# A four-layer graph kernel: row addresses from compares, degrees from gathered destinations, lists in portions, a feature-major encoder

## The chip, the cores and the metric

The kernel runs on one core of a Trainium2 chip. TensorE (PE) multiplies matrices into PSUM, VectorE (DVE) and ScalarE (ACT) work on the elements, GpSimd (POOL) issues indirect DMAs, SyncE (SP) issues the other DMAs. Each engine has its own stream of instructions and waits on semaphores for the others. The metric is the device time of one execution in microseconds, as the median of several runs.

## The reference

A graph of 3125 nodes with 128 features and 103125 edges, sorted by destination, goes through four layers, each followed by a residual and a layer norm:

```python
edge_index = jnp.stack([src, dst])
x = _layernorm(x + _L0_gnn_ref(x, edge_index, ...))                # encoder, then two GCN layers
x = _layernorm(x + _L1_gnn_ref(x, src, dst, edge_weight, ...))     # weighted mean of neighbours
x = _layernorm(x + _L2_gnn_ref(x, edge_index, edge_attr_16, ...))  # five layers with edge attributes
x = _layernorm(x + _L3_gnn_ref(x, edge_index, edge_attr_16, ...))  # sum over edges of (xW)[src] * ew
```

The part that this case turns on is the start of the first layer and the in-degree:

```python
deg = jax.ops.segment_sum(jnp.ones(row.shape[0], jnp.float32), col, num_segments=n)   # with self loops
h = jax.nn.relu(x @ W_enc + b_enc)
h = (h - bn_mean) * jax.lax.rsqrt(bn_var + BN_EPS) * bn_gamma + bn_beta
h = _gcn_conv(h, row, col, norm, W1, b1, n)
```

## The kernel before

Nodes are kept in 25 tiles of 128. The program has a preparation, which ends where the "pair loop" begins, and then the layers. The pair loop (L711, L1107, L1380) builds the adjacency matrix `A8` in fp8 from lists: for each node up to 64 slots (`SLOTS`) with the number of the source of each incoming edge, and its weight. All later sums over edges, but the last, are products with `A8` or with matrices made from the same lists. The last layer gathers rows of a table (L503).

There is no planner. Every engine's order is the order of its code; semaphores (`wait_ge`, `then_inc`) set what waits for what. On VectorE the helper `link` lets the engine wait until the instruction just issued is done.

The preparation goes like this. SyncE loads constants, then the destinations and sources by unit (`pos_i`, 101 rows of 1024 edges), two shifted copies of the destinations (`dst_p`, `dst_n`) for a check that they ascend, then x and all weights (L355 to L383). It then writes a table `rows_d` to DRAM, whose row r holds the sources and weights of the edges from 64r to 64r+127 (L392 to L400).

VectorE turns the destinations to float (L554), and TensorE turns them so that a partition has an edge (L1236). Then comes the histogram: for each of 101 units VectorE compares the node numbers of a window of 76 with the destinations of 8 x 128 edges (L578), and TensorE sums the one-hots (L1246). VectorE puts the windows together into one row of in-degrees (L593, L596), TensorE turns that row into columns with 25 products (L1254), two more products give sums over partitions (L1263, L1264), and VectorE makes the offset of each node's first edge by a prefix sum in five doublings (L624, L625). The offset divided by 64 is the row address (L631), its remainder says where in the 128 gathered slots the node's edges begin.

GpSimd waits for the addresses (`rows_ready`) and for the table, and gathers 25 times 128 rows, one per node (L511). Meanwhile the encoder runs node-major: TensorE turns a tile of x (L1300), multiplies it by `W_enc` (L1282) and adds the bias with a second product (L1284), and ScalarE takes the relu (L1018). VectorE then applies batch norm and the degree's root to all of T (L653 to L655), makes masks from offset and degree (L661 to L663), and from the gathered rows the lists `flat`: low 7 bits, high bits and a weight in three bfloat16 parts (L665 to L682). TensorE turns the lists (L1353), ScalarE copies them (L1071), and the pair loop starts with VectorE's one-hots (L707, L708).

## Time and profile before

| | |
|---|---|
| median of 3 runs | 3050.4 us (3049.07 to 3056.45) |
| profiled execution, its time | 3049.74 us |
| its span in the trace | 3047.4 us |
| mean granted clock of TensorE | 0.76 |
| busy: PE / PEld / DVE / ACT / POOL | 2420.3 / 1816.1 / 1380.2 / 654.4 / 807.6 us |
| first product of the pair loop | at 200.58 us |
| first gather by row address | at 116.10 us |

PE is the matmuls, PEld the weight loads beside them, SPq the queue of SyncE. A row of a timeline has the start in us, the length in us, engine, line of the kernel, operation, output and inputs, shape and count, and in square brackets the idle time of the engine just before and what ended it. A row of the view by stretches has the stretch, its length, the busy time of each engine with its count of instructions, the granted clock of TensorE as a share of 2.4 GHz, the mean busy share of the DMA engines and GB/s. A row by line has the shapes, the count, the busy us and the mean ns of one.

### The profile page before, as it was taken

The numbers are of one execution on the slowest core, as the hardware profiler recorded it, in microseconds if no ns is written. First come the engines' busy times: TensorE is split into PE (matmuls) and PEld (weight loads), VectorE is DVE, ScalarE is ACT, GpSimd is POOL, SyncE is SP. The second block draws the span as 40 slices with busy tenths as digits, with TensorE's granted clock in tenths as the row PEclk, the third lists the DMA queues.
The fourth block names the chain that finished last, engine by engine and source line by source line (L and its number), as shares of the span: only waits on it lengthen the run. The fifth ranks groups of instructions, "written<-read, shape, count | busy, mean of one in ns | idle before, by whom it ended". The sixth has DMA issues, their size and how long they took to land.

```text
span 3047.4 us, 61400 instructions
## 1 busy us (share of the span) xinstructions
PE 2420.3 (79%) x23968; PEld 1816.1 (60%) x23968; DVE 1380.2 (45%) x2793; ACT 654.4 (21%) x1485; POOL 807.6 (27%) x837
## 2 busy tenths in 40 slices
PE   6848889986988887999999999767765656677774
PEld 4636654444777776964555554467665556666764
DVE  8488864688789997960000010222222222222224
ACT  0124448201577774001110120100000000000000
POOL 0300000000000000000000000077777777777773
PEclk8555569998689998999999999855568786555555
DMA  3300000256000000200000000122222222222221
GB/s 90 44 28 0 0 14 1 79 177 109 3 4 4 4 3 7 58 28 1 1 1 1 1 1 1 30 59 57 59 58 58 58 57 58 59 58 58 59 58 43
DMA packets 98832, 113.21 MB, mean 37 GB/s; under 512 B 35812, under 2 KB 70153, under 8 KB 98395
## 3 DMA queue, kind: packets, MB, share of 16 engines
q0 software_dynamic: 27056, 56.28, 7.2%
q1 hardware_dynamic: 71598, 54.25, 6.7%
q8 instruction: 149, 2.44, 0.4%
q14 instruction: 29, 0.24, 0.0%
HBM read 104.84 MB, written 7.27 MB: 37 GB/s over the span
## 4 chain that ended last, share of the span: by engine, by line
PE 43%; POOL 23%; issue 16%; DVE 13%; DMA 2%; DVEq 1%; ACT 0%; POOLq 0%; SPq 0%; ACTq 0%
POOL quick_big L503 23%; PE quick_ps L1331 22%; PE quick_ps L1464 4%; PE quick_ps L1282 3%; PE quick_ps L1380 3%; DVE quick_hot_high L865 3%; PE quick_ps L1369 3%; PE quick_ps L1401 2%; PE quick_ps L1289 2%; DVE quick_hot_high L708 1%; PE quick_ps L1284 1%; DMA quick_big<-quick_low 1%; DVE quick_big L578 1%; DVE quick_hot_high L692 1%; PE quick_ps L1246 1%
## 5 line engine op out<-in xcount | busy, mean ns | idle before, releaser
L503 POOL DMA_INDIRECT quick_big<-quick_table,quick_idx x808 | 783.5, 970 | 2070.6 <-DVE quick_idx L958 1824.5
L1502 PE MATMUL quick_ps<-quick_big 128*128 128x128 f32 x1616 | 383.3, 411 | 324.2 <-DVE quick_big L970 288.4
L1502 PEld LDWEIGHTS quick_ps<-quick_big 128*128 128x128 f32 x1616 | 327.2, 301 | 378.4 <-DVE quick_big L970 314.8
L1331 PE MATMUL quick_ps<-quick_A,quick_T 128*128 128x512 fp8e4 (+1 forms) x2625 | 533.5, 359 | 15.4 <-DVE quick_T L737 15.4
L1331 PEld LDWEIGHTS quick_ps<-quick_A,quick_T 128*128 128x128 bf16 x2625 | 224.8, 99 | 266.2 <-issue 34.2
L1508 PEld LDWEIGHTS quick_ps<-quick_big 128*128 128x128 f32 x1616 | 335.2, 315 | 0.0
L1508 PE MATMUL quick_ps<-quick_big 128*128 128x76 f32 x1616 | 333.5, 395 | 0.0
L966 DVE COPY quick_idx<-quick_src_e 128x8 int32 (+1 forms) x98 | 16.9, 172 | 578.9 <-DMA quick_big<-quick_table,quick_idx 578.9
L970 DVE TENSOR_TENSOR quick_big<-quick_big,quick_ps 128x512 f32<-128x512 f32 x202 | 138.9, 688 | 230.6 <-PE quick_ps L1502 212.1
L1199 ACT COPY quick_big<-quick_ps 128x128 f32<-128x128 f32 x101 | 26.9, 266 | 1005.1 <-PE quick_ps L1496 1005.1
L578 DVE TENSOR_TENSOR quick_big<-quick_const,quick_rel_e 128x608 f32<-128x608 f32 (+1 forms) x303 | 231.0, 788 | 2.7 <-PE quick_ps L1246 1.4
L1369 PE MATMUL quick_ps<-quick_hot_high,quick_hot_low 64*128 64x25 bf16 x9600 | 154.9, 173 | 90.2 <-DVE quick_hot_high L865 73.3
L1380 PE MATMUL quick_ps<-quick_hot_high,quick_hot_low 128*128 128x50 bf16 x1600 | 185.2, 275 | 36.0 <-DVE quick_hot_high L708 28.2
L1331 PE MATMUL quick_ps<-quick_A,quick_big 128*128 128x512 fp8e4 (+1 forms) x1050 | 205.5, 357 | 0.0
L1369 PEld LDWEIGHTS quick_ps<-quick_hot_high,quick_hot_low 64*128 64x128 bf16 x9600 | 137.2, 95 | 112.9 <-issue 86.3
L1380 PEld LDWEIGHTS quick_ps<-quick_hot_high,quick_hot_low 128*128 128x128 bf16 x1600 | 149.5, 149 | 71.8 <-issue 67.2
L687 DVE TENSOR_TENSOR quick_hot_low<-quick_iota_b,quick_T 128x768 bf16<-128x768 bf16 x200 | 189.9, 950 | 0.1
L1401 PE MATMUL quick_ps<-quick_big,quick_T 128*128 128x128 f32 x1250 | 182.9, 306 | 0.0
L1010 ACT COPY quick_PTc<-quick_ps 128x512 f32<-128x512 f32 (+1 forms) x70 | 38.0, 542 | 659.9 <-PE quick_ps L1331 648.5
L1401 PEld LDWEIGHTS quick_ps<-quick_big,quick_T 128*128 128x128 f32 x1250 | 166.4, 214 | 7.4 <-issue 5.3
L1093 ACT ACTIVATE quick_T<-quick_iota_b,quick_T 128x128 bf16<-128x128 bf16 x400 | 139.0, 395 | 122.8 <-PE quick_ps L1369 112.3
L1331 PEld LDWEIGHTS quick_ps<-quick_A,quick_big 128*128 128x128 bf16 x1050 | 92.3, 99 | 108.8 <-issue 6.8
(197 smaller groups left out, 2415.0 us busy)
## 6 DMA issues: line engine op xcount, KB each, us to landing
quick_big<-quick_low SPq DMA_DIRECT2D x101, 256.0 KB, 3.8
quick_big<-quick_table,quick_idx POOLq DMA_INDIRECT x808, 2.5
quick_big<-in_edge_attr_dram SPq DMA_DIRECT2D x200, 64.0 KB, 1.8
quick_wlist<-quick_big SPq DMA_DIRECT2D x1, 2080.0 KB, 6.8
quick_T<-quick_wlist SPq DMA_DIRECT2D x1, 2080.0 KB, 16.4
quick_table<-quick_T SPq DMA_DIRECT2D x6, 256.0 KB, 2.2
out_dram<-quick_X SPq DMA_DIRECT2D x1, 1536.0 KB
quick_big<-in_dst_dram SPq DMA_DIRECT2D x2, 402.5 KB
```

Source lines behind the costliest of these rows:

```text
L503: pool.indirect_dma_start(out=out_of(r, t), out_offset=None, in_=table[:, :], in_offset=bass.IndirectOffsetOnAxis(ap=idx[:, r, t:t + 1], a ...
L578: return tt(to, iota[:, 0:WIN].unsqueeze(1).broadcast_to([P, U, WIN]), wide(rel_e[:, bass.ds(u * U, U)], WIN), ALU.is_equal)
L687: return tt(hot_low[:, b, 0:n_c * P].rearrange("p (c l) -> p c l", c=n_c), iota_b[:, :].unsqueeze(1).broadcast_to([P, n_c, P]), wide(lists ...
L970: tt(sl, sl, ps[:, 7, :].rearrange("p (t f) -> p t f", t=4), ALU.mult).then_inc(msg_ready, 1)
L1093: ins = act.activation(squares[:, c * P:(c + 1) * P], iota_b[:, :], ACT.Square, bias=minus_low[:, bass.ds(m * ca + c, 1)])
L1331: ins = mm(p_bank(k)[:, 0:wide_n], parts[:, j, part, :], A8[:, j, c * P:c * P + wide_n], start=(j == 0 and part == 0), stop=(j == NT - 1 a ...
L1369: ins = mm(ps[:, 4 + 2 * g + h, at:at + NT], hot_low[sl, b, c * P:(c + 1) * P], hot_high[sl, b, part, c * NT:(c + 1) * NT], start=(n_p == ...
L1380: ins = mm(ps[:, 4 + r, c * 2 * NT:(c + 1) * 2 * NT], low[:, c, :], high[:, c, :], start=True, stop=True)
L1401: ins = mm(p_bank(k0 + par)[:, i * P:(i + 1) * P], T[:, j, :], AW[:, 2 * par + i, j, :], start=False, stop=False, skip_group_check=True)
L1464: ins = mm(ps[0:EK + 1, b, bass.ds(col, WIN)], eas[:, r, t, :], hot_d[:, r, t, :], start=False, stop=False, skip_group_check=True)
L1502: ins = mm(ps[:, 7, t * P:(t + 1) * P], ea_t[:, r, :], EWB[:, 4 * h + t, :], start=True, stop=True)
L1508: ins = mm(ps[:, b, bass.ds(col, WIN)], G[:, r, t, :], hot_d[:, r, t, :], start=False, stop=False, skip_group_check=True)
```

## The change

**Addresses.** The block r of 64 edges ends at edge 64r+63. Since destinations ascend, the row in which node n's edges begin is the number of blocks whose last destination is less than n. VectorE compares 3200 node numbers (`iota_n`) with the last destination of a block in each of the 101 units at once, for the 16 blocks of a unit one after another, three buffers; TensorE sums each `past` over the units with 25 one-column products into one column per tile. Histogram, its turn and the prefix sum are gone.

**Degrees.** The table's rows have a third pair of columns, the destinations (1536 bytes for 1024), so that a slot belongs to the node where the gathered destination equals its number. That compare is the mask, and its sum is the in-degree. `dst_p` and `dst_n` are gone; the check that destinations ascend is made on the rows by unit, and the windows of later stages are checked against their unit's first and last destination.

**Portions.** VectorE makes masks and lists for 6, 5, 5, 5 and 4 tiles, each behind its own semaphore; TensorE's turns take the first 16 tiles of all five lists, then the rest.

**Encoder.** `W_enc` is now the stationary side, one product of 512 columns per chunk; the output has features on partitions, so that bias and batch norm are per-partition scalars of two ScalarE activations. TensorE turns it back, ScalarE copies it, VectorE multiplies by the degree's root.

**Order of loads.** SyncE writes the table ahead of x and the weights.

On VectorE, from the start to the gather's release. The names: `quick_T` holds the destinations as floats, `quick_A` the numbers and the compares' outputs (and later the gathered rows), `quick_row_i` the addresses. Before, the first rows are

```order
L554 CAST quick_T<-quick_big 101x1024 [waits quick_dve_done,quick_pos_in]
L556 CAST quick_T<-quick_big 101x1024 [waits quick_dve_done]
L558 TENSOR_SCALAR quick_big<-quick_big 101x1024 [waits quick_dve_done]
L559 CAST quick_big<-quick_big 101x1024 [waits quick_dve_done]
L570 TENSOR_TENSOR quick_rel_e<-quick_ps,quick_dis_e 128x4x101 [waits quick_dve_done,quick_pos_turned]
L570 TENSOR_TENSOR quick_rel_e<-quick_ps,quick_dis_e 128x4x101
L573 CAST quick_src_e<-quick_ps 128x4x101 [waits quick_pos_turned]
L573 CAST quick_src_e<-quick_ps 128x4x101
L585 UNCONDITIONAL_BRANCH [waits quick_dve_done]
```

and now

```order
L565 TENSOR_TENSOR quick_A<-quick_const 128x3200 [waits quick_dve_done,quick_const_in]
L567 TENSOR_SCALAR quick_node_id<-quick_const 128x25
L569 CAST quick_T<-quick_big 101x1024 [waits quick_dst_in]
L575 TENSOR_SCALAR quick_A<-quick_A,quick_T 101x3200 [waits quick_dve_done]
L575 TENSOR_SCALAR quick_A<-quick_A,quick_T 101x3200 x2
L575 TENSOR_SCALAR quick_A<-quick_A,quick_T 101x3200 [waits quick_past_used] x13
L577 CAST quick_T<-quick_big 101x1024 [waits quick_src_in]
L580 CAST quick_row_i<-quick_ps 128x25 [waits quick_dve_done,quick_past_used]
L584 TENSOR_SCALAR quick_vec<-quick_vec 128x1 [waits quick_dve_done,quick_loaded]
L595 TENSOR_TENSOR quick_rel_e<-quick_ps,quick_dis_e 128x4x101 [waits quick_dve_done,quick_pos_turned]
```

The wait is for the destinations alone; the compares stand where the mask, the low row and the turned tables stood, and these come behind the wait on the loads.

On SyncE, from the first destinations to x (`quick_rows` is the table in DRAM, `quick_X` the nodes' features). Before:

```order
L355 DMA quick_big<-in_dst_dram 100x1024 [waits quick_filled]
L355 DMA quick_big<-in_dst_dram 1x725
L355 DMA quick_big<-in_src_dram 100x1024
L355 DMA quick_big<-in_src_dram 1x725
L355 DMA quick_big<-in_dst_dram 128x805
L355 DMA quick_big<-in_dst_dram 85x1
L355 DMA quick_big<-in_dst_dram 128x805
L355 DMA quick_big<-in_dst_dram 84x1
L355 DMA quick_X<-in_x_dram 128x24x128
```

and now

```order
L361 DMA quick_rows<-in_src_dram 1611x64 [waits quick_pads_in]
L361 DMA quick_rows<-in_src_dram 1610x64
L361 DMA quick_rows<-in_src_dram 7x3 x2
L361 DMA quick_rows<-in_edge_weight_dram 1611x64
L361 DMA quick_rows<-in_edge_weight_dram 1610x64
L361 DMA quick_rows<-in_edge_weight_dram 7x3 x2
L361 DMA quick_rows<-in_dst_dram 1611x64
L361 DMA quick_rows<-in_dst_dram 1610x64
L361 DMA quick_rows<-in_dst_dram 7x3 x2
L361 DMA quick_big<-in_dst_dram 99x1
L361 DMA quick_big<-in_dst_dram 1x1
L361 DMA quick_dis_e<-in_c_base_dram 128x808
```

The twelve pieces of the table, and three small loads behind them, stand between the sources and x; x and all weights follow as before.

The core of the diff:

```diff
+BLOCKS = U * P // SLOTS
+LIST_TILES = [(0, 6), (6, 5), (11, 5), (16, 5), (21, NT - 21)]
...
+        iota_n = work[:, 5 * NT * P:6 * NT * P]
+        past = work[0:NU, 3 * NT * P:3 * NT * P + 3 * NP // 2].bitcast(BF16).rearrange("p (b n) -> p b n", b=3)
...
@@ gpsimd
-            pool.wait_ge(table_in, 8 * 16)
-            for j in range(NT):
-                pool.indirect_dma_start(out=RAW[:, j, :], out_offset=None, in_=rows_d[:, :],
-                                        in_offset=bass.IndirectOffsetOnAxis(ap=row_i[:, 1, j:j + 1], axis=0)
-                                        ).then_inc(lists_in, 16)
+            pool.wait_ge(table_in, 12 * 16)
+            for r, (c, w) in enumerate(LIST_TILES):
+                for j in range(c, c + w):
+                    pool.indirect_dma_start(out=RAW[:, j, :], out_offset=None, in_=rows_d[:, :],
+                                            in_offset=bass.IndirectOffsetOnAxis(ap=row_i[:, j:j + 1], axis=0)
+                                            ).then_inc(lists_in[r], 16)
@@ vector
+            link(tt(iota_n.rearrange("p (j c) -> p j c", j=NT), iota.unsqueeze(1).broadcast_to([P, NT, P]),
+                    wide(tile_base, P), ALU.add), False)
+            v.wait_ge(dst_in, 32)
             link(v.tensor_copy(pos_f[:, 1, :], pos_i[:, 1, :]))
             v.sem_inc(pos_ready, 1)
+            for i in range(BLOCKS):
+                if i >= 3:
+                    v.wait_ge(past_used, i - 2)
+                last = i * SLOTS + SLOTS - 1
+                ts(past[:, i % 3, :], iota_n[0:NU, :], pos_f[:, 1, last:last + 1], None, ALU.is_gt).then_inc(past_ready, 1)
+            v.wait_ge(src_in, 5 * 16)
             link(v.tensor_copy(pos_f[:, 0, :], pos_i[:, 0, :]))
             v.sem_inc(pos_ready, 1)
+            v.wait_ge(past_used, BLOCKS)
+            link(v.tensor_copy(row_i[:, :], ps[:, 0, 0:NT]))
+            v.sem_inc(rows_ready, 1)
+            v.wait_ge(loaded, LOADED[0] * 16)
...
+            def in_list(c, w):
+                sl = slice(c, c + w)
+                link(tt(M1[:, sl, :], RAW[:, sl, 4 * SLOTS:6 * SLOTS], wide(node_id[:, sl], P), ALU.is_equal))
+                link(v.tensor_reduce(deg[:, DEG_IN, sl], M1[:, sl, :], AX.X, ALU.add), False)
+
+            def list_of(c, w):
+                sl = slice(c, c + w)
+                one, two = M2[:, sl, 0:SLOTS], M2[:, sl, SLOTS:2 * SLOTS]
+                link(v.scalar_tensor_tensor(out=M2[:, sl, :], in0=RAW[:, sl, 0:2 * SLOTS], scalar=1.0, in1=M1[:, sl, :],
+                                            op0=ALU.add, op1=ALU.mult))
+                link(tt(one, one, two, ALU.add))
...
+            for r, (c, w) in enumerate(LIST_TILES):
+                v.wait_ge(lists_in[r], 16 * w)
+                in_list(c, w)
...
+                list_of(c, w)
+                if c + w in (16, NT):
+                    v.sem_inc(flat_ready, 1)
...
-            link(tt(T[:, :, :], T[:, :, :], bn[:, 1:2, :].broadcast_to([P, NT, P]), ALU.mult))
-            link(tt(T[:, :, :], T[:, :, :], bn[:, 2:3, :].broadcast_to([P, NT, P]), ALU.add))
             link(tt(T[:, :, :], T[:, :, :], wide(deg[:, DIS, :], P), ALU.mult))
@@ scalar
+                    act.activation(to, z_bank(k)[:, 0:w * P], ACT.Relu, bias=vec[:, 4:5]).then_inc(z_free_act, 1)
+                    act.wait_ge(*z_taken(k))
+                    act.activation(to, to, ACT.Identity, scale=vec[:, 7:8], bias=vec[:, 8:9]).then_inc(enc_ready, 1)
@@ tensor
+            for i in range(BLOCKS):
+                pe.wait_ge(past_ready, i + 1)
+                for j in range(NT):
+                    ins = mm(ps[:, 0, j:j + 1], past[:, i % 3, j * P:(j + 1) * P], ones_b[0:NU, :],
+                             start=False, stop=False, skip_group_check=True)
+                ins.then_inc(past_used, 1)
...
+            pe.wait_ge(loaded, LOADED[0] * 16)
+            pe.wait_ge(rows_ready, 1)
...
+                if st == "enc":
+                    mm(z_bank(k)[:, 0:w * P], W[:, 0, :], PTc[:, slot[k], 0:w * P], start=True, stop=True).then_inc(z_ready, 1)
+                    return
```

## Rows read from the trace of the kernel before

**Rows 1.** The page's chain that ended last: shares of the span by line.

```profile
POOL quick_big L503 23%; PE quick_ps L1331 22%; PE quick_ps L1464 4%; PE quick_ps L1282 3%; PE quick_ps L1380 3%; DVE quick_hot_high L865 3%; PE quick_ps L1369 3%; PE quick_ps L1401 2%; PE quick_ps L1289 2%; DVE quick_hot_high L708 1%; PE quick_ps L1284 1%; DMA quick_big<-quick_low 1%; DVE quick_big L578 1%; DVE quick_hot_high L692 1%; PE quick_ps L1246 1%
```

**Rows 2.** Timeline of TensorE, 80 to 330 us: the degrees' turn, first pair products.

```profile
95.87 10.82 PE L1254 MATMUL quick_ps<-quick_const,quick_big 1*128 1x1 f32 x50 [4.79 <-DVEq L598]
...
200.58 1.70 PE L1380 MATMUL quick_ps<-quick_hot_high,quick_hot_low 128*128 128x50 bf16 x16 [1.71 <-ACT quick_big L1071]
```

**Rows 3.** Busy time by stretches: histogram, encoder and gather, pair loop.

```profile
20.00:91.00 71.00, 57.80 (x811) 40.09 (x808) 69.11 (x99) 0.00 (x0) 0.00 (x0) 0.76 0.16 38
...
109.00:148.00 39.00, 38.45 (x126) 27.69 (x125) 6.31 (x31) 7.54 (x15) 23.83 (x25) 0.54 0.62 82
...
200.00:250.00 50.00, 41.63 (x362) 33.86 (x363) 41.51 (x89) 22.59 (x46) 0.00 (x0) 0.50 0.10 43
```

**Rows 4.** Timeline of GpSimd: first and last of 25 gathers.

```profile
116.10 1.08 POOL L511 DMA_INDIRECT quick_A<-quick_rows,quick_row_i  x1 [115.64 <-DVEq L649]
...
146.29 0.95 POOL L511 DMA_INDIRECT quick_A<-quick_rows,quick_row_i  x1 [0.30 <-issue]
```

**Rows 5.** Timeline of VectorE, 0 to 330 us.

```profile
10.76 0.69 DVE L554 CAST quick_T<-quick_big 101x1024 f32<-101x1024 int32 x1 [6.53 <-DMA quick_big<-in_src_dram]
...
12.44 0.70 DVE L558 TENSOR_SCALAR quick_big<-quick_big 101x1024 int32<-101x1024 int32 x1
...
16.00 1.59 DVE L573 CAST quick_src_e<-quick_ps 128x404 int32<-128x404 f32 x2
...
147.80 3.49 DVE L653 TENSOR_TENSOR quick_T<-quick_T,quick_big 128x3200 f32<-128x3200 f32 x1 [32.04 <-ACT quick_T L1018]
...
158.50 3.49 DVE L661 TENSOR_TENSOR quick_A<-quick_const,quick_offs 128x3200 f32<-128x3200 f32 x1 [0.15 <-DVE quick_T L655]
...
161.91 3.48 DVE L662 TENSOR_TENSOR quick_A<-quick_const,quick_offs 128x3200 f32<-128x3200 f32 x1
...
168.95 3.49 DVE L665 SCALAR_TENSOR_TENSOR quick_A<-quick_A 128x3200 f32<-128x3200 int32 x1
...
172.48 1.82 DVE L667 TENSOR_TENSOR quick_A<-quick_A 128x1600 f32<-128x1600 f32 x1
...
174.34 1.02 DVE L668 TENSOR_SCALAR quick_A<-quick_A 128x1600 int32<-128x1600 f32 x1
...
194.69 0.39 DVE L698 MEMSET quick_A<- 128x400 int32 x1 [0.27 <-DVE quick_T L682]
...
196.41 0.69 DVE L707 TENSOR_TENSOR quick_hot_low<-quick_big 128x1024 bf16<-128x1024 bf16 x1 [0.33 <-DVE quick_big L700]
...
203.87 0.69 DVE L707 TENSOR_TENSOR quick_hot_low<-quick_big 128x1024 bf16<-128x1024 bf16 x1 [0.35 <-PE quick_ps L1380]
```

**Rows 6.** Timeline of SyncE's queue: destinations, x, last vector, table of sources, of weights.

```profile
4.32 0.63 SPq L355 DMA_DIRECT2D quick_big<-in_dst_dram  x2
...
7.93 8.41 SPq L355 DMA_DIRECT2D quick_X<-in_x_dram  x2
...
24.52 0.43 SPq L355 DMA_DIRECT2D quick_big<-in_L_gnn_bn_var_dram  x1
...
35.92 5.34 SPq L355 DMA_DIRECT2D quick_rows<-in_src_dram  x4
...
41.30 5.68 SPq L355 DMA_DIRECT2D quick_rows<-in_edge_weight_dram  x4
```

**Rows 7.** VectorE by line and shape: three casts to bfloat16.

```profile
L679 DVE CAST quick_T<-quick_A 128x1600 bf16<-128x1600 f32 x1 | 1.8, 1819 | 0.0
...
L604 DVE CAST quick_iota_b<-quick_const 128x128 bf16<-128x128 f32 x1 | 0.2, 216 | 0.0
...
L720 DVE CAST quick_big<-quick_dis_e 128x808 bf16<-128x808 int32 x1 | 0.6, 581 | 0.0
```

**Rows 8.** Timeline of TensorE, 640 to 650 us: eight look-ups.

```profile
640.21 0.36 PE L1310 MATMUL quick_ps<-quick_deg_b,quick_hot_low 128*128 128x25 bf16 x8 [0.35 <-DVE quick_hot_low L764]
```

**Rows 9.** The table's tile: time from issue to landing of its gathers.

```profile
DMA to landing us min/median/max: 2.6/7.6/16.0
```

More of the change, by code:

```diff
@@ L108, in sem @@
             return sems.enter_context(nc.semaphore("quick_" + name))
-        const = sb("const", [P, 4 * P + 1 + 2 * NT])
-        own_row = const[:, 4 * P:4 * P + 1]
-        iota_pair = const[:, 4 * P + 1:]
-        ident, ones, iota, below = (const[:, i * P:(i + 1) * P] for i in range(4))
+        const = sb("const", [P, 3 * P + 1 + 3 * NT])
+        own_row = const[:, 3 * P:3 * P + 1]
+        iota_pair = const[:, 3 * P + 1:3 * P + 1 + 2 * NT]
+        tile_base = const[:, 3 * P + 1 + 2 * NT:]
+        ident, ones, iota = (const[:, i * P:(i + 1) * P] for i in range(3))
         A8 = sb("A8", [P, NT, NP], FP8)
@@ L231, in quick_program @@
         rows_ready = sem("rows_ready")
-        lists_in = sem("lists_in")
+        lists_in = [sem(f"lists_in{r}") for r in range(len(LIST_TILES))]
         flat_ready = sem("flat_ready")
@@ new lines, in _ @@
+            v.sem_inc(set_up, 1)
+            link(tt(less[:, 0:U * P - 1], dst_u[:, 1:U * P], dst_u[:, 0:U * P - 1], ALU.is_lt), False)
+            link(v.tensor_copy(unit_at[0:NU, 0:1], next_i))
+            link(tt(less[:, U * P - 1:U * P], unit_at[0:NU, 0:1], dst_u[:, U * P - 1:U * P], ALU.is_lt))
+            link(v.tensor_reduce(flags[0:NU, 0:1], less[:, :], AX.X, ALU.max), False)
+            link(ts(unit_at[:, 1:2], own_row, float(USTEP), float(-WOFF), ALU.mult, ALU.add))
+            link(ts(unit_at[:, 2:3], unit_at[:, 1:2], float(WIN), None, ALU.add))
@@ L799, in stats_of @@
                 link(ins, False)
-            roots = [2]
+            roots = [3]
             def norm(out_t):
@@ L1058, in mid, with back @@
                 act.copy(T3[:, sl, 1, :], T[:, sl, :]).then_inc(mid_ready, 1)
-            roots = [0]
+            roots = [1]
             act.sem_inc(grp_free, 2)
-            root_of()
-            stage("enc")
+            act.wait_ge(root_asked, 1)
+            act.activation(vec[:, 6:7], vec[:, 5:6], ACT.Sqrt).then_inc(root_done, 1)
+            act.wait_ge(set_up, BN)
+            def back(m):
+                c, w = CHUNKS[m]
+                act.wait_ge(back_ready, m + 1)
+                act.copy(T[:, c:c + w, :].rearrange("p t f -> p (t f)"), ps[:, 6 + m % 2, 0:w * P]).then_inc(back_taken, 1)
+            for k in range(len(CHUNKS)):
+                move(k)
+                if k:
+                    take(k - 1)
+                if k == 2:
+                    act.wait_ge(set_up, CHECKED)
+                if k > 1:
+                    back(k - 2)
+            take(len(CHUNKS) - 1)
+            back(len(CHUNKS) - 2)
+            back(len(CHUNKS) - 1)
             act.wait_ge(low_row_out, 16)
             for m in range(10):
-                k, half = m // 2, m % 2
+                half, k = m // 5, m % 5
+                if m == 5:
+                    root_of()
                 w = (8 if half == 0 else PAIRS - 8) * P
@@ L1343, in stage, with back @@
                 product(ks[-1])
-            stage("enc", lambda k: turn(k, X))
+            def back(m):
+                pe.wait_ge(enc_ready, m + 1)
+                if m >= 2:
+                    pe.wait_ge(back_taken, m - 1)
+                for i in range(CHUNKS[m][1]):
+                    ins = pe.transpose(ps[:, 6 + m % 2, i * P:(i + 1) * P], enc_t[:, m % 2, i * P:(i + 1) * P], ident)
+                ins.then_inc(back_ready, 1)
+            for k in range(len(CHUNKS)):
+                turn(k, X)
+                if k == 0:
+                    turn_weights()
+                else:
+                    product(k - 1)
+                if k > 1:
+                    back(k - 2)
+            product(len(CHUNKS) - 1)
+            back(len(CHUNKS) - 2)
+            back(len(CHUNKS) - 1)
+            pe.wait_ge(set_up, WEIGHTS)
+            pe.wait_ge(set_up, IDENT)
+            pe.wait_ge(back_taken, len(CHUNKS))
             for m in range(10):
-                k, half = m // 2, m % 2
-                if m in (0, 4):
-                    pe.wait_ge(flat_ready, 1 + m // 4)
+                half, k = m // 5, m % 5
+                if k == 0:
+                    pe.wait_ge(flat_ready, 1 + half)
                 if m >= 4:
```

333 lines of the change are left out of this document (143 added, 190 removed).

## The prediction

> **What bounds the kernel now.** I read the chain that ended last first: its largest shares are the row gather and the adjacency products of the later stages [rows 1], which the change leaves as they are. What it rewrites lies ahead of the pair loop, whose first product starts at 200.58 us [rows 2]. So the question is how much earlier that one product can start; everything behind it then moves along.
>
> The table by stretches and the timelines show what those 200 us are. From 20 to 91 us VectorE builds one-hot windows for the degree histogram, 69.11 of 71 us busy [rows 3]. TensorE then turns the counts with 25 products, 10.82 us from 95.87 [rows 2]. The gather by row address starts at 116.10 [rows 4]. VectorE waits 32.04 us for the encoder and works without a gap to speak of from 147.80 to the first one-hots of the pair loop at 196.41: batch norm, masks, lists [rows 5]. The first product comes 4.2 us after that, since TensorE and ScalarE still turn and copy the last lists.
>
> **The change, part by part.** I build a new timetable from zero and compare its start of the pair loop with 200.58.
>
> *Destinations.* Now SyncE issues the destinations at 4.32 and VectorE can cast at 10.76, because it waits for the sources and two constants as well [rows 5, 6]. New: fewer memsets stand ahead (issue about 3.5), and the wait is for destinations alone. I take the same 5 us from issue: 8.5, and 0.69 for the cast: 9.2. Building the numbers 0 to 3199 (one add of 3200, as 3.49 us [rows 5]) lies in that wait, from about 4.4 to 8.
>
> *Sixteen compares.* 3200 numbers against one column, float32 in, bfloat16 out; no row shows this form. Bounds: the cast of 1600 took 1.82 us (one element at a time, so 3.49 for 3200), the casts of 128 and of 808 took 0.216 and 0.581, which is 0.537 ns an element and 1.87 us for 3200 [rows 7]. Source and target of the 1.82 us cast are cut differently (25 pieces of 64 against one run of 1600); in the other two both are unbroken, as here. I take 1.87. Instructions without a wait between them start 0.08 us closer than they last (158.50 and 161.91, 3.49 each [rows 5]), so 1.8 a compare and 28.8 for 16.
> The Trainium skill ("VectorE: DVE Perf Modes", section "Mode 2×_2P — use both read ports for one tensor") says that a single-source operation on SBUF runs two float32 elements a cycle if the outermost sizes of source and target are both even or equal. By that rule it is 1.87 as well; by the one-at-a-time row, 3.49. The trace's three casts agree with the rule (25 against 1600 is slow).
>
> *Four hundred products beside them*, 25 per compare, one column each. The look-ups, also with new 128x128 bfloat16 weights each, are 8 in 0.36 us [rows 8]: 1.1 us for 25, less than a compare even if a lower clock doubles part of it. So VectorE paces. The upper bound is the float32 turn, 10.82 us for 25 [rows 2].
> The Trainium skill ("TensorE: Matmul & The Clock Gate", section "LDWEIGHTS (loading the stationary operand)") gives columns / 1.2 ns for a weight load, 107 ns here. By that 25 products take an estimated 2.7 us and TensorE paces; the look-ups' 0.36 us for 8 contradicts it.
>
> *Gather start.* 9.2 + 28.8, then 1.3 for the last block's products, the source cast and the row numbers: 39.3, where it is 116.10 now. The prefix sum, the histogram copies and their turn are gone. The table must be in by then: SyncE took 5.4 us for four source pieces (35.92 to 41.30) [rows 6]; three sets from about 8.5 (after the zero rows have landed) end at 25, landed at 28. Covered by 11 us.
>
> *Constants.* The price of putting the table first: the loads of x and weights, issued from 7.93 to 24.95 now [rows 6], follow it. 25 + 1.2 for three new small ones + 17 + 0.8 for the vectors = 44, landed at 46. VectorE waits for them right after the row numbers, so it idles from 39 to 46, and everything queued behind it waits too: the encoder's batch-norm vector, and with it ScalarE and TensorE. Bounds: 40 (no wait) and 56 (if the loads double in length against the gather).
>
> *VectorE between that and the lists.* The mask, the low row and the two turned tables, 12.44 to 17.59 now [rows 5], 5.2; batch-norm vector, weight copies, order checks over 1024 elements and flags, some 25 short instructions, about 6.6: 58. The first six tiles of the gather have landed long before: 39.3 + 5 x 1.258 (the interval in [rows 4]) + 0.95 + up to 7.6 = 54.
>
> *Lists in five portions.* An instruction that waits for the one before costs n/0.96 + 190 ns (1600 elements, 172.48 to 174.34 [rows 5]); with two elements at a time, half the slope (1600 in 1.02). A portion has 4 such of 128 per tile, 4 of 64, 4 casts of 64, and 3 at the double rate of 64. For five tiles: 4 x 0.857 + 8 x 0.523 + 3 x 0.357 = 8.7; six 9.1; four 7.0, and 0.7 for degrees: 42.8. That is more than the 25.5 us between 168.95 and 194.4 now: a compare and a sum over 3200 are new (7.0), and 60 more fixed parts. But two masks (7.0) and their product (3.5), which stood ahead of it, are gone. Gather portions arrive every 6.3 us and are used every 8.7, so VectorE paces here too: 58 + 42.8 = 100.8.
>
> *Then* inverse and roots 1.1, one multiplication of 3200 at 3.5 (of three; the other two became ScalarE's activations), and the 2.0 from 194.4 to 196.41: first one-hots at 107.4, first product 0.95 later, 108.3. The last turns (25, and five copies, under 5 us) and ScalarE's root are hidden behind those 6.6 us. The encoder, with VectorE's two multiplications (7.0) gone from the path, has from 51 to 84 for seven chunks, and nothing needs it before 84.
>
> *What may be late.* Gather rows are 1.5 times as long. The landing was 2.6 to 16.0 us [rows 9], with the table of roots, which is now later, moving beside it. The last portion is needed at 94 and issued by 70.5, so 24 us hide that.
>
> **Sum.** 200.58 - 108.3 = 92.3 us. The profiled execution took 3049.74, 0.7 below the median of the runs (3050.4). 3049.7 - 92.3 = 2957, with 0.7 for the median 2958.
>
> **Rivals.**
> 1. *Compares one at a time*, 3.41 apart. For: the row of 1.82 for 1600. Then the gather starts at 65.5, its first portion is in 10.5 us later (7.2 to issue, 3.3 to land, near the least of [rows 9]) at 76, the lists end at 118.8, the pair loop starts at 126.3: 74.3 us, 2976. The constants' wait disappears in it, which is why 26 us cost only 18.
> 2. *Products pace the blocks*, at the 1.70 us for 16 of the pair loop's [rows 2], 2.66 for 25. Gather at 55, portion in at 65.5, pair loop at 115.8: 84.8 us, 2965. Against: the look-ups [rows 8].
> 3. *TensorE at the upper clock level in the pair loop.* It runs at 0.50, the 1.2 GHz level, throughout [rows 3], and VectorE waits 0.35 for it every two batches [rows 5]; without that wait 100 x 0.35 = 35 us more, at most: about 2925 to 2950. Against: TensorE again idles before the loop, as it does now at 0.50.
> 4. *Slower: the one-column products cost what the float32 turn costs*, 10.82 a block, on the path to the row numbers. 16 x 10.82 = 173, gather at 183, portion in at 194, lists until 236, pair loop at 244: 43 us more, 3093. The point from which it decides is where the pair loop starts at 200.58 again: gather at 140, so 8.1 us a block, 0.33 a product; the turn has 0.43, the look-ups 0.045.
> 5. *The new checks of the input send the work to the general program*, many times as long. Nothing speaks for it; the bounds checked are those of the windows used before.
>
> **How the numbers follow.** Forecast 0.75, its own range 2948 to 2968, from the two bounds of the constants' wait. Rival 1 0.11, rival 2 0.07, rival 3 0.04, rival 4 0.02, rival 5 under 0.01. The range 2944 to 2977 takes in the forecast and rivals 1 and 2, and leaves out 3, 4 and the outer tails. A change under 0.3% (9 us) can't be told from none here. All but rivals 4 and 5 are faster by far more: 0.97 faster, 0.01 within, 0.02 slower.
>
> **What would show it.** In the new profile: compares of 3200 at about 1.87 us, starting 1.8 apart; TensorE done with a block before the next; the first indirect DMA near 39; a wait of VectorE on loads of some 7 us behind the row numbers; portions of 8.7 us with no wait on the gather; the first pair product near 108, and from there each stage as long as before. Wrong would be: blocks paced by TensorE, a wait on a list portion, or a pair loop of another length than now.

## The result and the profile after

The changed kernel takes 2981.4 us, median of 4 runs (2978.5 to 2985.4), beside 3049.7 for the kernel before: a ratio of 0.978, 95% interval 0.976 to 0.979. It is faster, but by 68 us where 92 were forecast; 2981 lies outside the range of 2944 to 2977. Its profiled execution took 2978.8, with a span of 2976.6.

The preparation came out as the timetable had it. VectorE's timeline of the changed kernel (start, length, line, tiles, shapes, count, and the idle time before with what ended it), answering to [rows 5]:

```profile
8.62 0.69 DVE L569 CAST quick_T<-quick_big 101x1024 f32<-101x1024 int32 x1
9.45 28.82 DVE L575 TENSOR_SCALAR quick_A<-quick_A,quick_T 101x3200 bf16<-101x3200 f32 x16 [0.15 <-DVE quick_T L569]
...
39.19 0.19 DVE L580 CAST quick_row_i<-quick_ps 128x25 int32<-128x25 f32 x1 [0.32 <-PE quick_ps L1260]
42.79 0.15 DVE L584 TENSOR_SCALAR quick_vec<-quick_vec 128x1 f32<-128x1 f32 x1 [3.41 <-DMA quick_vec<-in_L_gnn_b_enc_dram]
...
55.14 0.96 DVE L633 TENSOR_TENSOR quick_A<-quick_A,quick_node_id 128x768 f32<-128x768 int32 x1
...
59.38 0.36 DVE L644 CAST quick_T<-quick_A 128x384 bf16<-128x384 int32 x1
...
68.17 0.49 DVE L644 CAST quick_T<-quick_A 128x320 bf16<-128x320 int32 x1
...
97.82 0.42 DVE L652 TENSOR_TENSOR quick_T<-quick_A,quick_T 128x256 bf16<-128x256 f32 x1
...
104.98 0.69 DVE L707 TENSOR_TENSOR quick_hot_low<-quick_big 128x1024 bf16<-128x1024 bf16 x1 [0.35 <-DVE quick_big L700]
```

Sixteen compares in 28.82 us, a wait for the loads behind the row numbers, lists from 55.14 to 98.2 without a wait on the gather, one-hots at 104.98. TensorE's sums and the first pair product, answering to [rows 2]:

```profile
13.19 0.83 PE L1260 MATMUL quick_ps<-quick_ones_b,quick_A 101*128 101x1 bf16 x25 [0.97 <-DVE quick_A L575]
...
106.09 1.82 PE L1421 MATMUL quick_ps<-quick_hot_high,quick_hot_low 128*128 128x50 bf16 x16 [4.88 <-DVE quick_hot_high L708]
```

TensorE does a block in 0.83 us and then waits 0.97 for VectorE. The pair loop starts at 106.09 instead of 200.58. GpSimd's first and last gather, answering to [rows 4], the landing of its rows ([rows 9]), and SyncE's table and x ([rows 6]):

```profile
39.72 1.08 POOL L519 DMA_INDIRECT quick_A<-quick_rows,quick_row_i  x1 [39.27 <-DVEq L581]
...
73.14 0.94 POOL L519 DMA_INDIRECT quick_A<-quick_rows,quick_row_i  x1 [0.30 <-issue]
```

```profile
DMA to landing us min/median/max: 2.9/3.4/6.5
```

```profile
18.94 5.94 SPq L361 DMA_DIRECT2D quick_rows<-in_dst_dram  x4
...
26.31 4.99 SPq L361 DMA_DIRECT2D quick_X<-in_x_dram  x2
```

The same stretches of 71 and 50 us as in [rows 3] (length, busy time of PE, PEld, DVE, ACT and POOL, granted clock, DMA share, GB/s): in the first the histogram has given way to compares and lists, in the second, the pair loop, nothing has changed.

```profile
20.00:91.00 71.00, 33.09 (x402) 24.43 (x402) 63.75 (x102) 20.59 (x34) 27.06 (x25) 0.83 0.45 124
...
106.00:156.00 50.00, 39.24 (x347) 32.35 (x348) 40.10 (x87) 21.58 (x43) 0.00 (x0) 0.50 0.10 43
```

So 94.5 us are won at the first pair product, where the forecast had 92.3, and part is lost behind it. Stage by stage (from VectorE's and GpSimd's first and last instructions in the two profiles): ahead of the first one-hots 91.4 won, pair loop 221.6 and 221.3 us long, first two layers 329.2 and 325.6, loop over the weighted lists 448.2 and 465.4, edge layers 776.3 and 776.4, last gather 1028.6 and 1034.6, end 47.0 and 48.3. The sum of the differences is the 70.8 us between the spans. The largest loss is the loop over the weighted lists, the weighted mean of the third layer. VectorE's high one-hots of that loop in the kernel before and in the changed one (count, shortest, median and longest in ns, first and last start):

```profile
L692 DVE TENSOR_TENSOR quick_hot_high<-quick_iota_b,quick_T x200: 354/358/369, 747.2 to 1195.5; 128x200 bf16<-128x200 bf16 x100
```

```profile
L692 DVE TENSOR_TENSOR quick_hot_high<-quick_iota_b,quick_T x200: 353/358/369, 651.9 to 1117.3; 128x200 bf16<-128x200 bf16 x100
```

The same 200 instructions of the same length are spread over 17 us more. By the view of stretches TensorE has the same products in it, at another clock and with more idle time, before and after:

```profile
747.00:1196.00 449.00, 371.67 (x10871) 331.45 (x10872) 388.49 (x666) 319.48 (x816) 0.00 (x0) 0.84 0.01 3
```

```profile
652.00:1118.00 466.00, 376.27 (x10873) 334.88 (x10874) 388.88 (x666) 319.54 (x816) 0.00 (x0) 0.81 0.01 3
```

No line of this loop was edited. What differs is seen where TensorE jumps back to the loop's start, four times. TensorE there, the kernel before:

```profile
1005.24 0.71 PE L1415 MATMUL quick_ps<-quick_W,quick_PTc 128*128 128x128 f32 x4
1009.23 1.47 PE L1369 MATMUL quick_ps<-quick_hot_high,quick_hot_low 64*128 64x25 bf16 x96 [3.27 <-issue]
1010.62 0.60 PE L1219 MATMUL quick_ps<-quick_zero_b 1*128 1x512 bf16 x1
```

and the changed one, with VectorE's last one-hot ahead of it:

```profile
774.64 0.71 PE L1456 MATMUL quick_ps<-quick_W,quick_PTc 128*128 128x128 f32 x4
...
776.35 0.78 DVE L865 TENSOR_TENSOR quick_hot_high<-quick_hot_high,quick_T 128x600 bf16<-128x600 bf16 x1
...
779.77 0.92 PE L1410 MATMUL quick_ps<-quick_hot_high,quick_hot_low 64*128 64x25 bf16 x55 [4.42 <-DVE quick_hot_high L865]
...
782.36 0.75 PE L1410 MATMUL quick_ps<-quick_hot_high,quick_hot_low 64*128 64x25 bf16 x41 [1.67 <-issue]
```

Before, one wait of 3.27 us and then 96 products in one go; now a wait of 4.42, put down to VectorE, which had been done 2.6 us earlier, then 55 products, a second wait of 1.67 for nothing that the profile shows, and the other 41. Waits of which no engine is the cause pointed at TensorE's own code. Its packets, in the stretch from 652 to 1118 us (packets, MB, share of 16 engines' span):

```profile
q8 instruction: 95, 1.56, 1.4%
```

A packet is a piece of an engine's code that the DMA engines bring: 95 of 16 KB in 466 us. Between two jumps the trace has 1746 products and as many weight loads, some 3500 instructions; in that time 15 packets come in the kernel before and 16 in the changed one, and 13 or 14 in the same stretch of e9 below, which has the same products and no jump. So the loop's code is loaded again in each iteration, and one or two packets more come with each jump. At the jump shown two of them run side by side, started 0.0 and 0.5 us after the start of the last product and 1.9 and 1.8 us long; in the kernel before one starts 1.9 us ahead of the start of the last product, one 0.5 behind it, 1.2 us each.

The Trainium skill ("Runtime: NRT & Kernel Launch", section "Instruction fetch mechanics") says that an engine streams its code in blocks of 16 KB, 256 instructions, ahead in order only; that TensorE's store is 2048 instructions; and that a taken branch to a target outside the current window of two blocks stops the engine until the target's block is there. The body of this loop, some 3500 instructions, is longer than either; the trace agrees, with a wait at each jump and 15 or 16 packets in each iteration. How many instructions TensorE holds no run here shows.

### The profile page after: what moved, and what is told of

It is laid out like the page before. It is cut to its first block, busy times and chain, and to the rows that moved or that the text cites. A ratio compares the mean times of both kernels' runs of the same rounds, so it can differ in the third digit from the quotient of the medians.

```text
span 2976.6 us, 59789 instructions
## 1 busy us (share of the span) xinstructions
PE 2382.0 (80%) x23439; PEld 1797.5 (60%) x23439; DVE 1325.0 (45%) x2740; ACT 662.4 (22%) x1499; POOL 817.0 (27%) x837
## 4 chain that ended last, share of the span: by engine, by line
PE 42%; POOL 25%; issue 15%; DVE 13%; DVEq 2%; DMA 1%; SPq 1%; another core or an unknown queue 0%; POOLq 0%; ACT 0%; ACTq 0%
POOL quick_big L510 25%; PE quick_ps L1351 22%; PE quick_ps L1505 4%; PE quick_ps L1421 3%; DVE quick_hot_high L865 3%; PE quick_ps L1410 3%; PE quick_ps L1302 3%; PE quick_ps L1442 3%; PE quick_ps L1309 2%; DVE quick_hot_high L708 1%; SPq L361 1%; DVE quick_hot_high L692 1%; DVE quick_X L811 1%; DVE quick_hot_low L764 1%; PE quick_ps L1304 1%
## 5 line engine op out<-in xcount | busy, mean ns | idle before, releaser
L1543 PE MATMUL quick_ps<-quick_big 128*128 128x128 f32 x1616 | 409.2, 433 | 285.2 <-DVE quick_big L970 249.4
L1543 PEld LDWEIGHTS quick_ps<-quick_big 128*128 128x128 f32 x1616 | 350.6, 320 | 344.6 <-DVE quick_big L970 278.2
L1549 PEld LDWEIGHTS quick_ps<-quick_big 128*128 128x128 f32 x1616 | 350.6, 328 | 0.0
L1549 PE MATMUL quick_ps<-quick_big 128*128 128x76 f32 x1616 | 350.2, 410 | 0.0
L681 DVE TENSOR_TENSOR quick_big<-quick_const,quick_rel_e 128x608 f32<-128x608 f32 x202 | 160.1, 793 | 0.1
L1351 PEld LDWEIGHTS quick_ps<-quick_A,quick_big 128*128 128x128 bf16 x1050 | 92.3, 99 | 108.8 <-issue 7.0
```

The costliest lines, as they stand in the source:

```text
L681: return tt(to, iota[:, 0:WIN].unsqueeze(1).broadcast_to([P, U, WIN]), wide(rel_e[:, bass.ds(u * U, U)], WIN), ALU.is_equal)
L1351: ins = mm(p_bank(k)[:, 0:wide_n], parts[:, j, part, :], A8[:, j, c * P:c * P + wide_n], start=(j == 0 and part == 0), stop=(j == NT - 1 a ...
L1543: ins = mm(ps[:, 7, t * P:(t + 1) * P], ea_t[:, r, :], EWB[:, 4 * h + t, :], start=True, stop=True)
L1549: ins = mm(ps[:, b, bass.ds(col, WIN)], G[:, r, t, :], hot_d[:, r, t, :], start=False, stop=False, skip_group_check=True)
```

## The experiments

Theory A: the change removed and added TensorE code ahead of the loop, so the loop stands elsewhere against the packets; that was all it said ahead of e1 to e4. From e5 on it says how: the packet that holds the jump's target (the target's packet) has few instructions left behind the target, and a second wait follows when they are done. Rival B: the loop is met by the clock control at another time. Rival C: scatter. All runs, with the ratio to the kernel before on the same chip, the loop's length in the profile, and how many products follow a jump until the second wait:

| run | median us | ratio (95%) | loop us | second wait at product |
|---|---|---|---|---|
| before | 3049.7 | | 448.2 | none |
| changed | 2981.4 | 0.978 (0.976-0.979) | 465.4 | 55 |
| e1 changed, +246 instructions | 2974.7 | 0.976 (0.972-0.979) | 460.4 | 60 |
| e2 changed, +128 | 2967.3 | 0.972 (0.969-0.976) | 449.2 | none |
| e3 before, +12 | 3053.8 | 1.001 (0.999-1.003) | 449.0 | none |
| e4 changed, delayed | 2983.1 | 0.978 (0.974-0.981) | 460.7 | 55 |
| e5 changed, +64 | 2976.7 | 0.976 (0.973-0.978) | 462.9 | 23 |
| e6 before, +128 | 3063.5 | 1.005 (1.003-1.006) | 460.9 | 58 |
| e7 changed again | 2979.7 | 0.975 (0.973-0.977) | 465.1 | 55 |
| e8 changed, +192 | 2981.3 | 0.977 (0.975-0.979) | 460.6 | 87 |
| e9 changed, written out | 2961.0 | 0.972 (0.969-0.974) | 445.0 | no jump |
| e10 changed, +128 and two edits | 2962.3 | 0.970 (0.969-0.972) | 448.2 | none |
| e11 before, written out | 3047.6 | 0.999 (0.997-1.000) | 443.8 | no jump |
| e12 written out and two edits | 2955.8 | 0.968 (0.966-0.970) | 445.3 | no jump |

The totals of one kernel scatter by up to 10 us either way (the kernel before 3041 to 3063), the loop's length between two profiles with the same loop code in the same place by 0.3 to 1.0 (465.4 and 465.1, 449.2 and 448.2), and by 4.7 with the delay of e4; so the cause is read from the loop.

**Moved code.** e1, e2, e5 and e8 put products of zeros into TensorE's idle start, where they take up to 3.5 us of a wait of 6.5; the first sum of the compares starts at 11.40 us in e1 and e2, as in the changed kernel. Such products are called a pad.

```diff
             zero_bank(0)
+            for _ in range(123):        # e2: 64, e5: 32, e8: 96
+                mm(ps[:, 0, 0:1], zero_b[0:1, 0:P], zero_b[0:1, 0:1], start=False, stop=False, skip_group_check=True)
             for i in range(BLOCKS):
```

> The changed kernel with 123 products of one column of zeros (246 instructions) put into TensorE's idle start, ahead of the compares' sums, so that all later TensorE code stands 246 instructions further on. The loop over weighted lists (from its first to its last high one-hot 448 us in the kernel before, 465 us in the changed one) then starts at place 14 of a block of 256 instructions, where it is 13 in the kernel before and 24 in the changed one. Theory A, the loss is TensorE's code fetch, which depends on where the loop stands in its 16 KB packets: the stage falls back to 448 us, within 3, and the total from 2981 to about 2964. Rival B, the loss comes from the stage being met by the clock control at another time: the pad is hidden, the times of the stage stay, 465 and 2981. Rival C, it is scatter from run to run: 448 to 465 without a pattern.

Measured: 460.4 us, and 2974.7 in all: a miss. The step that failed is the place that I gave the two kernels: I counted TensorE's instructions in both from their start, and the counts of two different preparations can't be set against each other. Within one kernel they can: 246 is 10 short of a packet, and the second wait moved by 5 products, from 55 to 60.

> As before, but 64 products (128 instructions), so that the loop starts at place 152, half a block away from both kernels. Theory A: the stage's length differs from 465 by more than 5 us, in which direction is not known beforehand. Rival B: 465 and 2981 within 3 us, since nothing moves in time. Rival C: no pattern.

449.2 us, and 14 us less in all than the changed kernel: the loss of the loop is gone, though no line of it was touched. Rival C falls with this run and e7. Rival B does not fall with this run alone, since the loop began at 660.4 us here and at 651.9 in the changed kernel; but e10, with the same pad, begins it at 652.8 and takes 448.2, and e6 begins it 1.3 us later than the kernel before and takes 12.7 longer. That the pad's products themselves do it is excluded by e1, e5 and e8, which have them and stay at 460 to 463. TensorE at the jump (852 us), the wait as before and 96 products behind it:

```profile
850.98 0.71 PE L1458 MATMUL quick_ps<-quick_W,quick_PTc 128*128 128x128 f32 x4
855.03 1.47 PE L1412 MATMUL quick_ps<-quick_hot_high,quick_hot_low 64*128 64x25 bf16 x96 [3.34 <-issue]
```

**The same in the kernel before.** e3 (6 products) and e6 (64):

```diff
             for b in range(7):
                 zero_bank(b)
+            for _ in range(6):          # e6: 64
+                mm(ps[:, 0, 0:1], zero_b[0:1, 0:P], zero_b[0:1, 0:1], start=False, stop=False, skip_group_check=True)
```

> The kernel before with 6 such products (12 instructions) behind the zeroing of the banks, so that its loop starts at place 25, as in the changed kernel (24) instead of at 13. Theory A: the kernel before loses what the changed one lost: the stage goes from 448 to about 465 us and the total from 3050 to about 3067. Rivals B and C: 3050 within 4 us, the stage 448.

449.0 us and no loss: a miss for the same reason as e1.

**The delay.** e4 does VectorE's clearing four times:

```diff
-            link(v.memset(A8_words[:, :, ((NT - 1) * P + CLAST) // 4:], 0))
+            for _ in range(4):
+                link(v.memset(A8_words[:, :, ((NT - 1) * P + CLAST) // 4:], 0))
```

> The changed kernel with VectorE's clearing of the last columns of A8 done four times instead of once just ahead of the pair loop: everything behind it comes some 1.7 to 2.5 us later, TensorE's code stays where it is. Theory A: the stage stays at 465 within 3 us, the total rises by 1.5 to 3 us to 2983 or 2984. Rival B, the time at which the stage meets the clock control matters: the stage changes by more than 5 us.

First one-hots at 108.7 instead of 105.0 (2.2 us of it because the loads ended later, at 45.0), 2983 in all, loop 460.7, 4.7 us shorter: outside A's bound of 3, but not the 16 us of e2. The second wait is still at product 55; the first was 3.0 and 3.2 us at two of the four jumps and 4.2 and 4.3 at the others (4.0 to 4.4 in the changed kernel). So when the packets start varies with time; where the target's packet ends does not.

> The changed kernel with 32 products of zeros (64 instructions) in TensorE's idle start. What the first runs left of theory A: in the two versions that are slow in the loop over weighted lists (465 and 460 us) an instruction packet of 16 KB starts within 0.2 us of the end of an iteration, and the packet of the jump's target 0.5 to 1.1 us later runs beside it (1.8 us instead of 1.0); in the fast ones (448, 449, 449) the useless packet is 1.8 us earlier. So what counts is whether the loop's end stands just behind a packet's boundary. A: 64 instructions further on it doesn't, the stage takes 449 within 3, the total comes to about 2966. Rival B (the time of the stage or the products themselves matter, not the place): 460 to 465 and about 2980.

A miss, 462.9 us and 2976.7 in all, and the run that gave the mechanism. The overlap of two packets at the jump is gone, as expected, and the first wait is back to 3.0 us, but a longer second wait comes after 23 products:

```profile
848.55 0.71 PE L1458 MATMUL quick_ps<-quick_W,quick_PTc 128*128 128x128 f32 x4
852.29 0.49 PE L1412 MATMUL quick_ps<-quick_hot_high,quick_hot_low 64*128 64x25 bf16 x23 [3.03 <-issue]
855.48 1.15 PE L1412 MATMUL quick_ps<-quick_hot_high,quick_hot_low 64*128 64x25 bf16 x73 [2.71 <-issue]
```

23 is 55 less 32, the products of the pad: the target's packet ends there, and the next one has not come yet. That next packet starts at 852.55, with the first of the 23 products, and takes 1.35 us.

> The kernel before with 64 such products (128 instructions) behind the zeroing of the banks. Its useless packet stands 1.8 us ahead of the loop's end, as in the changed kernel moved by 128; so 128 more should bring the boundary to the loop's end. Theory A: the kernel before now has the slow loop too, 460 to 465 us instead of 448, a packet within 0.3 us of each iteration's end, and about 14 us more in all (3060 against 3046 beside it). Rival B: 449 and 3046 to 3052.

Hit: 10 us slower by the medians than the kernel before beside it (0.3 to 0.6%), its loop takes 460.9, and its second wait stands at product 58.

```profile
942.58 0.71 PE L1417 MATMUL quick_ps<-quick_W,quick_PTc 128*128 128x128 f32 x4
947.80 0.97 PE L1371 MATMUL quick_ps<-quick_hot_high,quick_hot_low 64*128 64x25 bf16 x58 [4.52 <-DVE quick_hot_high L865]
950.91 0.71 PE L1371 MATMUL quick_ps<-quick_hot_high,quick_hot_low 64*128 64x25 bf16 x38 [2.14 <-issue]
```

> The changed kernel as it is, for a second profile and more times on the chip of these runs. Theory A: 460 to 465 us in the stage again and 2979 to 2985 in all, since its code stands where it stood. Rival C, scatter: the stage may as well take 448, and the total 2965.

465.1 us, product 55 at each jump: the place is the program's, not the run's.

> The changed kernel with 96 products of zeros (192 instructions). Behind each jump back in the loop over weighted lists TensorE does 55 products in the changed kernel, 60 when its code stands 10 instructions nearer, 23 when it stands 64 further on, and then waits a second time, 1.8 to 2.9 us; moved by 128 it has no second wait. Two instructions make a product, so the products till the packet's end are 55 + 5, 55 - 32, 55 - 64 + 128 = 119. Theory A: moved by 192 they are 55 - 96 + 128 = 87; at product 87 there is a second wait, shorter than at 55 (about 1 to 1.8 us), and the stage takes 452 to 459 us, between 449 and 465. Rival B: 449 or 465, no wait at 87.

Product 87 it is, with 1.38 us at the jump shown:

```profile
855.62 1.36 PE L1412 MATMUL quick_ps<-quick_hot_high,quick_hot_low 64*128 64x25 bf16 x87 [3.29 <-issue]
858.36 0.34 PE L1412 MATMUL quick_ps<-quick_hot_high,quick_hot_low 64*128 64x25 bf16 x9 [1.38 <-issue]
```

The length, 460.6, is 2 us over the range given: in this version the middle of the iteration, without a jump, is slower as well (34.3 to 35.4 us for 16 of VectorE's one-hots, half an iteration, instead of 33.9), and TensorE waits there once more, 0.5 to 1.3 us behind 92 products, for nothing that the profile shows. The theory as put does not account for that.

**Without the jump.** e9 and e11 write out TensorE's loop in the changed kernel and in the kernel before:

```diff
-            with pe.Fori(0, (PAIRS - 1) // 2 - 1) as i:
+            for i in range((PAIRS - 1) // 2 - 1):
```

> The changed kernel with TensorE's loop over weighted lists written out: the same products, no jump back. Theory A: both waits behind the jumps go (3.1 to 4.7 and 1.8 to 2.4 us, four times), only the ones that come from other engines stay; the stage takes 446 to 450 us, the total 2962 to 2968. Rival B, the time lost is not the jump's: 460 to 465 and 2980.

> The kernel before with the same loop written out, as the partner of the changed kernel written out (stage 445 us, 2961 in all): the two then differ by the preparation alone. Theory A: the stage falls from 448 to 445, the total by about 3 us or less, so that the difference to the changed kernel written out is 86 to 93 us, the gain forecast for the preparation (92). Rival B, the change costs something else in the later stages: the difference stays near 70.

445.0 and 443.8 us, both about 1 us under what was expected. Where the jump was, TensorE now waits 1.96 us for ScalarE's copy, a wait that lay under the jump's:

```profile
845.14 0.71 PE L1456 MATMUL quick_ps<-quick_W,quick_PTc 128*128 128x128 f32 x4
847.80 0.78 PE L1410 MATMUL quick_ps<-quick_hot_high,quick_hot_low 64*128 64x25 bf16 x48 [1.96 <-ACT quick_big L1100]
```

Written out, the change is worth 3047.6 - 2961.0 = 87 us, by spans 3042.4 - 2955.4 = 87.0, by the first one-hots 196.9 - 108.3 = 88.6, some 83 by the ratios to the kernel before beside each (0.999 and 0.972), and not the 68 of the two kernels as they stand. In that profile of e9 the loads landed at 46.2, where the forecast had 46.

**A version that beats both.** e10 moves the code by 128 instructions and takes two things that the profile after offers; e12 has the loop written out in place of the pad.

```diff
-LIST_TILES = [(0, 6), (6, 5), (11, 5), (16, 5), (21, NT - 21)]
+LIST_TILES = [(0, 6), (6, 6), (12, 4), (16, 6), (22, NT - 22)]
...
-            v.wait_ge(loaded, LOADED[0] * 16)
-            link(ts(vec[:, 5:6], vec[:, 3:4], EPS, None, ALU.add))
-            v.sem_inc(root_asked, 1)
...
+            link(ts(pos_i[:, 0, :], pos_i[:, 0, :], P - 1, None, ALU.bitwise_and))
+            link(v.tensor_copy(low_row.rearrange("u (t p) -> u t p", t=U), pos_i[:, 0, :].rearrange("u (p t) -> u t p", t=U)))
+            v.sem_inc(low_row_ready, 1)
             v.wait_ge(pos_turned, 1)
...
             v.sem_inc(turned_taken, 1)
+            v.wait_ge(loaded, LOADED[0] * 16)
+            link(ts(vec[:, 5:6], vec[:, 3:4], EPS, None, ALU.add))
+            v.sem_inc(root_asked, 1)
```

> The changed kernel with three things: 64 products of zeros ahead, as in the run moved by 128 (stage 449 us); the positions' subtraction, the sources' cast and the low row ahead of VectorE's wait for the loads, in which it idles 3.4 to 6.0 us; and portions of 6, 6, 4, 6 and 3 tiles for 6, 5, 5, 5 and 4, because the five casts of a portion of 6 take 0.36 us for 384 elements, those of a portion of 5 take 0.48 us for 320. Expected: lists begin at about 51.5 to 52.5 us instead of 55.1 to 57.1, take about 41.5 instead of 43.3, casts of the second portion take 0.36, first one-hots at 100 to 102 instead of 105.0 to 107.5; total about 2962, that is 4 to 6 us under the moved kernel's 2967 and 18 under the changed one's 2980. If VectorE comes to wait for gathered rows instead, the gain in the lists is smaller and a wait ahead of a portion shows.

2962.3 us, one-hots at 102.0. The wait for the loads is gone, and in its place VectorE waits for gathered rows, at the first portion only; the portion of 6 has its casts (four, not five) at 0.36 again:

```profile
44.83 0.15 DVE L600 TENSOR_SCALAR quick_vec<-quick_vec 128x1 f32<-128x1 f32 x1
...
53.67 0.96 DVE L632 TENSOR_TENSOR quick_A<-quick_A,quick_node_id 128x768 f32<-128x768 int32 x1 [1.20 <-DMA quick_A<-quick_rows,quick_row_i]
...
67.10 0.36 DVE L643 CAST quick_T<-quick_A 128x384 bf16<-128x384 int32 x1
...
101.98 0.69 DVE L706 TENSOR_TENSOR quick_hot_low<-quick_big 128x1024 bf16<-128x1024 bf16 x1 [0.35 <-DVE quick_big L699]
```

The lists begin at 53.7, not 51.5 to 52.5; they take 41.7 us to 95.3.

> The changed kernel with the loop written out instead of moved by a pad, the work drawn ahead of the wait for the loads and the even portions. From the parts: 2961 with the loop written out, and first one-hots at 102 instead of 105.0 to 108.3, so 2956 to 2959; the stage 445 us, and no wait behind a jump. If the two don't add up, 2962 as with the pad.

2955.8 us (2952 to 2960), loop 445.3, one-hots at 101.9: some 25 us under the changed kernel and 97 under the kernel before beside it.

## Why the prediction was wrong

The step that failed is the one on which the whole sum rests: that the rest is what "the change leaves as they are", so that "everything behind it then moves along". The preparation's terms hold, one by one:

| step | forecast | measured |
|---|---|---|
| cast of the destinations done | 9.2 | 9.3 |
| a compare, and from start to start | 1.87, 1.8 | 1.88, 1.80 |
| 25 products of a block | 1.1, under a compare | 0.83 |
| first gather | 39.3 | 39.7 |
| end of the wait for the loads | 46 (40 to 56) | 42.8; 44.8, 45.4 and 46.2 in other profiles |
| lists begin | 58 | 55.1 |
| five portions | 42.8 | 43.1 |
| first one-hots, first product | 107.4, 108.3 | 105.0, 106.1 |
| gain at the first product | 92.3 | 94.5 |
| pair loop and later | as long as before | 24 us longer in all |

- The loop over the weighted lists: 17 us, of which some 12 are shown to come from the place of the code. At each of four jumps the first wait is about 1 us longer (4.0 to 4.4 for 3.0 to 3.4) and a second of 1.7 to 2.2 is new, some 12 us. e6 brings them to the kernel before, e2 and e9 take the whole loss away (16 and 20 us). The other 5 us are TensorE's own busy time (376.27 for 371.67), at a granted clock of 0.81 for 0.84 of 2.4 GHz: the lower level, 1.2 GHz, lasts 10 to 14 us behind these jumps where it lasted 7, and comes for some 3 us more in the middle of two iterations (at 838.7 and 982.1). That this too comes from the place is not shown. By the view of stretches, e2, where the loop is fast, is nearly as busy, and e6, where it is slow, is not:

```profile
660.00:1110.00 450.00, 374.36 (x10870) 333.27 (x10871) 388.40 (x667) 317.66 (x811) 0.00 (x0) 0.82 0.01 3
```

```profile
748.00:1210.00 462.00, 371.62 (x10871) 331.00 (x10872) 388.93 (x666) 319.45 (x816) 0.00 (x0) 0.81 0.02 3
```

- The last gather: 6 us between the two profiles (1028.6 and 1034.6). In four profiles of the kernel before and its variants it takes 1022.7 to 1028.6, in ten of the changed one 1026.6 to 1036.3, so some 5 us may belong to the change; its code and GpSimd's are the same. The cause stays open; no run was made for it.
- The gain was read at the wrong instruction, 3 us: the first product came 4.2 us after the first one-hots before and comes 1.1 after them now, but the loop is as long from the one-hots as it was (221.6 and 221.3), so VectorE's start is what counts: 91.4 us won, and 196.4 - 107.4 = 89.0 in the timetable, not 92.3.
- The rest: the 3.6 us won in the first two layers are within that stage's scatter (324 to 333 us in the changed kernel and its variants), and of the 1.3 lost at the end the cause is not shown.
- Rival 1 gave 2976, close to 2981, but its mechanism is wrong: the compares took 1.88 us, not 3.49. That the time falls near its number is no support for it. Rivals 2 and 4 fall with the 0.83 us of a block, rival 3 with the clock of 0.50 in the pair loop.

The profile of before had the sign of it, unread. One line of the view by line, out of rows not shown ahead of the prediction, gives the loop's products 12.9 us of idle time that nothing in the profile ended (busy us, mean ns | idle, and what ended most of it):

```profile
L1369 PE MATMUL quick_ps<-quick_hot_high,quick_hot_low 64*128 64x25 bf16 x9600 | 154.9, 173 | 90.2 <-DVE quick_hot_high L865 73.3 <-issue 12.9 <-ACT quick_big L1076 3.8
```

That is 4 times 3.2 us, the jumps. A loop that loads its code anew in each iteration depends on the place of its code, and this change removes and adds TensorE code ahead of it. Nothing there told whether the new place would be a bad one; a term of 0 to +17 us, from the runs now known, would have moved the upper end of the range from 2977 to 2994.

The compares bore out what the Trainium skill ("VectorE: DVE Perf Modes", section "Mode 2×_2P — use both read ports for one tensor") says on even outermost sizes, and the portions show its other side: the cast of 6 tiles of 64 takes 0.36 us, that of 5 tiles 0.49, though it has fewer elements. The forecast had this in its sums without saying so: its 9.1 and 7.0 us for six and four tiles come out only with the four casts at the double rate, its 8.7 for five only without. Measured were 9.2, 7.6 with the degrees (7.7 forecast), and 8.7 to 8.9.

## What to carry to other kernels

A stage that no edit touches is not safe from an edit ahead of it in the same engine's code: where an engine's loop is so long that its code is loaded anew in each iteration, as here with 15 or 16 packets, moving it by 128 instructions took 16 us away in one kernel and added 13 in the other. Look in the profile for idle time of such a loop that is put down to "issue", or to an engine that had long been done, and count the products between the jump and the next wait; if it shows, write the loop out or move it by a pad. And portions of an even number of tiles kept casts at the double rate; the lists took 41.7 us instead of 43.1 with them.

## What the runs showed of the hardware

- A jump back in a loop of some 3500 TensorE instructions was followed by a wait of 3.0 to 4.7 us, where the same code without a jump waited 1.95 us for ScalarE. A second wait of 1.3 to 2.7 us came where 23 to 87 products (two instructions each) were left behind the target in its packet, and none in the four versions that by the same count had 116 to 122 left. It moved by one product for two instructions: behind 55, 60, 23 and 87 products for pads of 0, 246, 64 and 192 instructions.
- Of two instruction packets side by side at these jumps the first took 1.0 to 1.9 us and the second 1.7 to 2.3, one alone 0.9 to 1.5.
- Products of one column with new 101x128 bfloat16 weights ran 25 in 0.83 us, 33 ns each, at a granted clock of 1.00, the level of 2.4 GHz.
- The loads that VectorE waits for, issued in the same order, ended between 42.8 and 46.2 us in different profiles, with the gather beside them.
